# Attention with image tokens: inputs by columns, first heads loaded in the last batch, three units of five turned by the DMA

**Profiler page.** How to read it: one execution, slowest core, us unless ns; L and a number is a source line. 1 busy time by engine, 2 the same in 40 slices (tenths; PEclk the granted TensorE clock), 3 DMA queues, 4 the chain that set the end, 5 groups by cost and what they waited for, 6 DMA issues and landing times.

```text
span 1803.2 us, 48758 instructions
## 1 busy us (share of the span) xinstructions
PE 1736.2 (96%) x14421; PEld 1103.9 (61%) x14421; DVE 1244.6 (69%) x2872; ACT 1182.8 (66%) x2644; POOL 1230.7 (68%) x1414
## 2 busy tenths in 40 slices
PE   4999999599999999999999999999999999999899
PEld 2767666466666666665666666656566666666455
DVE  5445554277777777777777777767677777777684
ACT  2455455477777777777777777777777777777321
POOL 2122212388888888888788888878888888888310
PEclk7999999799999999999999999999999999999999
DMA  5445554734566445445555555465555445553133
GB/s 161 113 139 142 137 144 123 171 68 92 101 103 119 92 91 111 92 91 92 105 92 100 99 121 92 91 106 92 90 90 113 93 91 103 104 96 66 37 103 101
DMA packets 429986, 187.83 MB, mean 104 GB/s; under 512 B 387128, under 2 KB 417472, under 8 KB 429792
## 3 DMA queue, kind: packets, MB, share of 16 engines
q1 hardware_dynamic: 427488, 183.41, 49.4%
q10 hardware_dynamic: 2304, 2.14, 0.4%
HBM read 67.21 MB, written 34.39 MB: 56 GB/s over the span
## 4 chain that ended last, share of the span: by engine, by line
POOL 37%; PE 35%; issue 22%; DVE 3%; POOLq 1%; ACT 1%; DMA 0%; SPq 0%; ACTq 0%; DVEq 0%
POOL probs L586 16%; POOL probs L593 16%; PE bank L1286 13%; PE bank L1429 6%; PE bank L1430 4%; PE bank L1494 3%; POOL reduced L601 2%; POOL wkv L579 2%; PE bank L1344 2%; PE bank L1394 2%; PE bank L1403 1%; PE bank L1495 1%; POOL reduced L600 1%; PE bank L1434 1%; DVE reduced L1017 1%
## 5 line engine op out<-in xcount | busy, mean ns | idle before, releaser
L1429 PE MATMUL bank<-u_sb,late 127*128 127x508 f16 x2560 | 944.0, 375 | 0.0
L1430 PE MATMUL bank<-u_sb,late 127*128 127x508 f16 (+3 forms) x2560 | 761.1, 297 | 0.0
L1090 DVE TENSOR_REDUCE neg_max<-bank 128x1 f32<-128x508 f32 x640 | 439.3, 687 | 342.0 <-PE bank L1394 341.7
L579 POOL TENSOR_TENSOR wkv<-probs,wkv 128x508 f16<-128x508 f32 x320 | 358.8, 1121 | 199.6 <-ACT wkv L816 199.6
L1428 PE MATMUL bank<-v_ring,late 127*128 127x41 f16 x2560 | 468.1, 183 | 4.4 <-DVE late L1105 4.4
L1099 DVE SCALAR_TENSOR_TENSOR probs<-bank,probs 128x508 f32<-128x508 f32 x640 | 432.9, 677 | 4.6 <-PE bank L1430 4.6
L1428 PEld LDWEIGHTS bank<-v_ring,late 127*128 127x128 f16 x2560 | 246.7, 96 | 233.4 <-DVE late L1105 4.5
L593 POOL TENSOR_TENSOR probs<-probs,late 128x508 f32<-128x508 f32 x320 | 368.6, 1152 | 0.0
L586 POOL TENSOR_TENSOR probs<-probs,wkv 128x508 f32<-128x508 f32 x320 | 357.6, 1118 | 0.0
L1429 PEld LDWEIGHTS bank<-u_sb,late 127*128 127x128 f16 x2560 | 247.8, 97 | 166.2 <-issue 1.1
L1394 PE MATMUL bank<-x_sb,work 96*128 96x508 bf16 x640 | 241.8, 378 | 28.2 <-DMA x_sb<-k_parts 12.2
(11 more groups left out here) (166 smaller groups left out, 1803.7 us busy)
## 6 DMA issues: line engine op xcount, KB each, us to landing
x_sb<-k_parts SPq DMA_DIRECT2D x192, 79.4 KB, 3.5
x_sb<-in_x SPq DMA_DIRECT2D x16, 640.0 KB, 5.0
reduced<-in_ctx SPq DMA_DIRECT2D x32, 256.0 KB, 5.1
work<-q_parts SPq DMA_DIRECT2D x32, 240.0 KB, 3.4
u_parts<-u_sb SPq DMA_DIRECT2D x8, 825.5 KB, 4.2
u_sb<-u_parts SPq DMA_DIRECT2D x8, 825.5 KB, 5.4
v_parts<-v_sb SPq DMA_DIRECT2D x8, 820.0 KB, 8.0
v_ring<-v_parts SPq DMA_DIRECT2D x32, 205.0 KB, 3.7
```

Source lines behind the costliest of these rows:

```text
L579: nc.gpsimd.tensor_tensor(rows[:, 1, :, 0:TP], probs[:, j % PROB_RING, :].rearrange("p (k t) -> p k t", k=TT), rows[:, 0, :, 0:TP], ALU.su ...
L1090: nc.vector.tensor_reduce(neg_max[:, j % 4:j % 4 + 1], bank[S_BANK + j % 2][:, 0:T], AX.X, ALU.max, negate=True)\
L1429: nc.tensor.matmul(y, hi_k, u_sb[0:TP, par, GH[k]:GH[k] + T], start=(k == 0), stop=False)
L1430: done = nc.tensor.matmul(y[:, k * TP:T], hi_k, u_sb[0:TP, par, UL[k]:UL[k] + U_COLS[k]], start=False, stop=(k == TT - 1))
```

**Starting point.**

| what | us |
| --- | --- |
| median of three runs | 1802.84 |
| profiled execution, its own time | 1804.91 |
| its span | 1803.2 |
| TensorE busy in the span | 1736.2 (96%) |
| VectorE, ScalarE, GpSimd busy | 1244.6, 1182.8, 1230.7 |
| first Q product on the chain | 31.94 |
| TensorE's wait for the constants of GpSimd, before its first transpose | 15.4 |
| mean of GpSimd's weight of a turned unit (L586), of a plain one (L593) | 1.118, 1.152 |
| transpose by DMA, issue to landing, least, median, most | 2.5, 3.0, 5.7 |

**Computes.**

```python
text_ehs = encoder_hidden_states[:, :-4]          # 508 text tokens
ip_ehs = encoder_hidden_states[:, -4:]            # 4 image tokens
q, k_t, v_t = heads(x @ W_q), heads(text_ehs @ W_k), heads(text_ehs @ W_v)
probs_t = softmax(einsum('bhsd,bhtd->bhst', q, k_t) * Dh ** -0.5)
text_out = einsum('bhst,bhtd->bhsd', probs_t, v_t)
k_ip, v_ip = heads(ip_ehs @ W_k_ip), heads(ip_ehs @ W_v_ip)
qsem = l2norm(einsum('bhst,bte->bhse', probs_t, text_ehs))
sem = einsum('bhsn,...', qsem, l2norm(ip_ehs))    # qsem . ip_n
probs_ip = softmax(q . k_ip * Dh ** -0.5 + 0.5 * sem) * spatial_mask
out = (text_out + probs_ip @ v_ip) @ W_out + b_out + x
```

**Modification.** The host hands over x and ctx transposed (x_cols, ctx_cols) and the image tokens apart; TensorE's transposes of x and ctx go. The 320 rows of x become three tiles of 128, the last 64 rows twice, so the last tile's second part needs no product of its own. Scales come from each column's largest magnitude by one product with ones. Inputs are split one batch ahead, into two buffers, between V and Gram. The first two groups of heads are loaded while the last batch runs. In stage 2 units 0 and 2 of every five are plain and the other three turned; the loops of VectorE, ScalarE and GpSimd hold 20 units instead of 40; the head sums go from GpSimd to VectorE, two units further back, with a ring of ten buffers instead of four.

```diff
-        PAIRS_PER_ROUND = ROUND // 2
+        BODY = ROUND // 2
+        BODIES = UNITS // BODY
+        PERIOD, PLAIN_AT = 5, (0, 2)
...
+        def is_turned(j):
+            return j % PERIOD not in PLAIN_AT
...
-                pe.wait_ge(x_loaded, 16 * (b + 1))
-                for j in XT_JOB:
-                    free(j)
-                for c, (c0, cn) in enumerate(CT):
-                    j = XT_JOB[c]
-                    for s in range(ST):
-                        last = nc.tensor.transpose(bank[j[0]][0:cn, s * P:(s + 1) * P], x_sb[:, 0, s, c0:c0 + cn], ident[:, :])
-                    last.then_inc(bank_filled[j[0]], 1)
-                pe.wait_ge(ctx_loaded, 16 * TT * (b + 1))
-                for e in range(ET):
-                    j = CT_JOB[e]
-                    free(j)
-                    for k in range(TT):
-                        last = nc.tensor.transpose(bank[j[0]][:, k * TP:(k + 1) * TP], ctx_sb[0:TP, k, e * P:(e + 1) * P],
-                                                   ident[0:TP, 0:TP])
-                    last.then_inc(bank_filled[j[0]], 1)
...
+                pe.wait_ge(in_lo_split, 2 * b + 1)
                 for m, (c0, cn) in enumerate(CT):
                     j = Q_JOB[m]
-                    pe.wait_ge(bank_drained[XT_JOB[-1][0]], use(XT_JOB[-1], b))
                     free(j)
+                    third = [(wq[:, 0, NC - 1, c0:c0 + cn], x_b[:, 0, NC - 1, :]),
+                             (wq[0:64, 1, NC - 1, c0:c0 + cn], x_b[0:64, 0, NC - 1, :])]
...
+                free(SCALE_JOB)
+                if last_batch:
+                    pe.sem_inc(bank_filled[SCALE_JOB[0]], 1)
+                else:
+                    pe.wait_ge(sums_ready, 2 * (b + 2))
+                    spread_sums(SCALE_JOB, 0, 2)
...
-        Q_JOB = [(0, 2), (1, 2), (2, 2)]
...
-        G_JOB, GT_JOB = [(4, 3), (5, 3), (6, 3), (7, 4)], (3, 3)
+        Q_JOB = [(0, 1), (1, 1), (2, 1)]
+        K_JOB = [(3, 1), (4, 1), (5, 1)]
+        V_JOB = [(6, 1), (0, 2), (1, 2), (2, 2)]
+        IPS_JOB = (7, 2)
+        G_JOB, GT_JOB = [(3, 2), (4, 2), (5, 2), (6, 2)], (0, 3)
...
+            def column_sums(b):
+
+                dve.wait_ge(x_loaded, 16 * (b + 1))
+                nc.vector.tensor_reduce(col_max[:, ET:IN_TILES], raw_x, AX.X, ALU.max, apply_absolute_value=True).then_inc(stat_step, 1)
+                dve.wait_ge(ctx_loaded, 16 * (b + 1))
+                nc.vector.tensor_reduce(col_max[:, 0:ET], raw_ctx, AX.X, ALU.max, apply_absolute_value=True).then_inc(stat_step, 1)
...
                 for t in range(NC):
                     residual(t)
+                if not last:
+                    column_sums(b + 1)
                 for t in range(NC, 2 * NC):
                     residual(t)
...
+                        make_scales(b + 1, 1 - par)
+                    if k == 2 and not last:
+                        split_x(b + 1, 1 - par)
+                if not last:
+                    split_ctx(b + 1, 1 - par)
...
+            def columns_of(b):
+
+                sp.wait_ge(in_lo_split, 2 * b)
+                apart(sp)
+                load_columns(b)
+
+            def first_heads():
+
+                sp.wait_ge(in_lo_split, 2 * B)
+                sp.wait_ge(parts_saved, 1 + 16 * 2 * NC * (B - 1))
+                sp.wait_ge(v_saved, 1 + 16 * (B - 1))
+                sp.wait_ge(u_saved, 1 + 16 * (B - 1))
+                load_group(sp, 0, 0, 0)
+                load_values(sp, 0, 0, 0)
+                sp.dma_start(u_sb[:, 0, :], u_parts[0]).then_inc(u_loaded, 16)
+                load_group(sp, 0, 1, 1)
+                load_values(sp, 0, 1, 1)
...
-                if (j + T_LEAD) % 2 == 0 and not (last and j + T_LEAD >= ROUND):
+                if not is_turned(j + T_LEAD) and not (last and j + T_LEAD >= ROUND):
                     transposes(rnd, j + T_LEAD)
...
-            def reduce_head(g, slot):
-
-                pool.wait_ge(out_drained, 2 * g + 2)
-                apart(pool)
...
+            TURNED_LAG, PLAIN_LAG = 2, 5
 
             def units(rnd, first):
-                for j in range(ROUND):
-                    if j % 2 == 1:
+                for j in range(BODY):
+                    if is_turned(j):
                         remainder(rnd, j)
-                        if not (first and j < 2):
-                            weigh_odd(rnd, j - 2)
-                    elif not (first and j < 6):
-                        weigh_even(rnd, j - 6)
-                    if j % ST == REDUCE_AT % ST and not (first and j < REDUCE_AT):
-                        reduce_head(ROUND // ST * rnd + (j - REDUCE_AT) // ST, (j - REDUCE_AT) // ST % 2)
+                    if is_turned(j - TURNED_LAG) and not (first and j < TURNED_LAG):
+                        weigh_turned(rnd, j - TURNED_LAG)
+                    if not is_turned(j - PLAIN_LAG) and not (first and j < PLAIN_LAG):
+                        weigh_plain(rnd, j - PLAIN_LAG)
...
+            def reduce_head(g, slot):
+
+                dve.wait_ge(out_drained, 2 * g + 2)
+                apart(dve)
...
             LO_AT = 6
+            REDUCE_AT = LEAD + 3 + ST - 1
```

More of the change, by code:

```diff
@@ L111, in xattn_kernel @@
         vw = sb("vw", [96, B, C], fp32)
-        scale = sb("scale", [P, 4], fp32)
+        scale = sb("scale", [P, 2, 4], fp32)
         kept_scale = sb("kept_scale", [P, B, 2], fp32)
@@ L317, in xattn_kernel @@
         CTX_COL, X_COL, Q_COL, K_COL = range(4)
+        WK_COL, WV_COL, WQ_COL = range(3)
         V_DOWN, SEM_DOWN = 2.0 ** -16, 2.0 ** -13
@@ L336, in need, with __init__, at, kind @@
                 eng.wait_ge(signal, count)
[L338 to L351, removed]
+        def is_turned(j):
+            return j % PERIOD not in PLAIN_AT
+        class Stretch:
+            def __init__(self, units):
+                self.units = units
+                self.turned = [j for j in range(units) if is_turned(j)]
+                self.plain = [j for j in range(units) if not is_turned(j)]
+                assert units % PERIOD == 0 and len(self.turned) % RING == 0 and len(self.plain) % RING == 0
+            def at(self, rnd, j):
+                return rnd + j // self.units, j % self.units
+            def kind(self, j):
+                return self.turned if is_turned(j) else self.plain
+            def nth(self, rnd, j):
+                rnd, j = self.at(rnd, j)
+                return len(self.kind(j)) * rnd + self.kind(j).index(j)
+            def done_before(self, rnd, j, back):
+                own = self.kind(j)
+                n = own.index(j) - back
+                return self.units * (rnd + n // len(own)) + own[n % len(own)] + 1
+            def landed(self, eng, rnd, j, uses_before=0):
+                rnd, j = self.at(rnd, j)
+                need(eng, turned_landed[slot_of(j)],
+                     16 * (len(self.turned) // RING * rnd + self.turned.index(j) // RING + 1 - uses_before))
+        body, full = Stretch(BODY), Stretch(ROUND)
+        def slot_of(j):
+            return body.kind(j % BODY).index(j % BODY) % RING
+        def pair_of(j):
+            return body.kind(j % BODY).index(j % BODY) % 2
         def flat_rows(j):
-            return flat[:, j // 2 % RING]
+            return flat[:, slot_of(j)]
         block = stack.enter_context(nc.Block())
@@ L443, in turns @@
             def turns(rnd, b, half, u_par, first, last):
-                for j in range(1, ROUND, 2):
-                    turn(rnd, j)
+                for j in range(ROUND):
+                    if is_turned(j):
+                        turn(rnd, j)
+                    if first and j == 9:
+                        sp.wait_ge(u_saved, 1 + 16 * B)
+                        sp.dma_start(u_sb[:, 1, :], u_parts[1]).then_inc(u_loaded, 16)
                     n = j // (ROUND // 2)
@@ L495, in _ @@
         def _(pool):
+            nc.gpsimd.memset(ones[:, :], 1.0).then_inc(ones_made, 1)
             nc.gpsimd.memset(ident[:, :], 0.0).then_inc(consts_made, 1)
@@ L617, in _ @@
             units(0, True)
-            with pool.Fori(1, ROUNDS) as rnd:
+            with pool.Fori(1, BODIES) as rnd:
                 units(rnd, False)
-            weigh_odd(ROUNDS, -1)
-            for j in (-6, -4, -2):
-                weigh_even(ROUNDS, j)
-            for g in range(HEADS - 1 - (REDUCE_AT - ST) // ST, HEADS):
-                reduce_head(g, g % 2)
+            for j in range(PLAIN_LAG):
+                if j < TURNED_LAG and is_turned(j - TURNED_LAG):
+                    weigh_turned(BODIES, j - TURNED_LAG)
+                if not is_turned(j - PLAIN_LAG):
+                    weigh_plain(BODIES, j - PLAIN_LAG)
@@ L688, in ip_tokens, with batch @@
                 act.wait_ge(bank_drained[1], ip_use(1))
-            def batch(b, first, last):
-                act.wait_ge(bank_drained[SCALE_JOB[0]], use(SCALE_0, 0) if first else use(SCALE_JOB, b - 1))
-                apart(act)
-                for t in range(IN_TILES):
```

(159 more changed lines are left out.)

483 lines of the change are left out of this document (221 added, 262 removed).

**Forecast.** TensorE was taken to set the pace in both stages; 25 us (batches) + 9 (hole between stages) + 8 (start) + 28 (loops) = 70 us, so 1733 us, range 1714 to 1768 us.

**After the run.** New time over old: 0.9736, so faster.

The kernel took 1757.89 us (median of four runs, 1746.79 to 1761.79) against 1802.49 us before: ratio 0.9736, 95% interval 0.9686 to 0.9785. The gain is 45 us; 70 us were forecast. The fastest of the four runs had a mean granted TensorE clock of 0.989, the other three 0.981.

What follows compares the result with a forecast made beforehand.

Steps and rivals of the forecast that it cites:

- VectorE has room: Stage 2: the head sums leave GpSimd, which must follow TensorE's pace, for VectorE, which has room; no cost was counted.
- the start: Before the first products: they no longer wait for constants, transposes and three passes through scale rows; about 8 us gained.
- Two fp32 transposes of TensorE in five units instead of two and a half: Stage 2 loops: a TensorE transpose costs a unit 0.44 us; fewer save 0.22 us per five units, 28 us in 128 fives.
- The stated danger: Stage 2: GpSimd keeps its 0.61 us wait before each remainder, five units take 10.85 us, total 1844 us; slower 0.06.
- A batch gains 3.6 us: Stage 1: inputs split ahead shrink the 3.7 us gap to about 1.0 us; fewer products and scale jobs help; seven batches 25 us.
- the hole between the stages: TensorE's idle from 336.93 to 349.10 us, loading the first heads; loaded earlier, about 9 of its 12 us go.

**Why the prediction was right in direction and 25 us too optimistic.**

The change made the kernel 45 us faster: 1757.89 us against 1802.49 us, where 1733 us was forecast. The largest part of what was missing is one step: that the head sums, moved to VectorE, would cost nothing because VectorE has room. Next comes TensorE's clock in the first stage, to which the forecast gave no term. That the time still lies inside the stated range of 1714 to 1768 us owes something to the start, which gave more than was forecast.

1. *Two fp32 transposes of TensorE in five units instead of two and a half are worth 0.22 us in five, 28 us in all.* Right. With every second unit turned, loops of 20 and the head sums on GpSimd the kernel took 1768.34 us; with three of five 1734.61 us. That is 34 us. Twenty units without a wait took 40.84 us and 39.95 us in the two traces, 28 us in 640 units; the rest lies at waits of TensorE that come five times in one and twice in the other (15.2 and 11.9 us). GpSimd kept up: even with the head sums on it, it idled 0.29 us before each remainder. The stated danger, that its idle of 0.61 us would stay and GpSimd would set the pace, did not come: the idle time shrank to 0.52 us.

2. *VectorE has room for the head sums.* Wrong, and the main cause of the shortfall. By busy time it had room (69% of the span before). But the copy and the sum, which read and write SBUF, often waited until GpSimd's running instruction had ended: 1.23 us where 0.23 us is usual. Of 160 copies 72 and of 160 sums 45 were drawn out, and each of these ended within 0.1 us after a GpSimd instruction. Once in 20 units that delayed the norm for which TensorE waits. With the sums put back on GpSimd, all else unchanged, the kernel took 1734.61 us: 23 us less, of which 19.5 us lie in the second stage of the two traces. With two one-input reductions of the same length added on VectorE in their place it took 1736.19 us, and all 320 kept their length, though 254 of them ran beside a GpSimd instruction. So it is the wait for GpSimd that costs, not the work. By the Trainium skill, page "SBUF — State Buffer", section "Who interferes with whom", a VectorE instruction with two SBUF inputs contends with a GpSimd instruction that reads SBUF, as does a copy in a two-port mode, and the one that comes second blocks completely. The trace agrees: the sum started 0.03 us after GpSimd's instruction and ended 0.1 us after its end.

3. *A batch gains 3.6 us, seven 25 us.* Right for a batch at full clock, which took 32.6 us, in the trace of a run that left this stage alone, in place of 36.3 us: the gap between batches shrank as forecast, from 3.7 to 1.0 us. But the seven batches of the profiled run gained 15 us. The term left out TensorE's clock: once in each batch it was granted at half (1.2 of 2.4 GHz), for about 3.4 us in six and 6.8 us in the last, which made the Gram products 8.35 us long instead of 6.67. Set against seven batches at full clock this cost about 14 us, in the trace before about 3 us. Part of that is chance: with the same first stage such stretches came seven, five or two times in seven batches in different runs. Each began during the 24 narrow fp32 products of the image scores or just behind them. With the Gram transposes in another bank, so that the 1.0 us of waiting for ScalarE is gone, the kernel took 1744.48 us and three stretches came; as they vary so much without that edit, this does not show that the wait brings them. What decides how many come stays open.

4. *The start gains 8 us, the hole between the stages 9 us.* Measured 11.5 and 7.4 us. TensorE's own hole shrank by 11 us, but another wait took its place: the first heads' loads were issued ahead of the last store of V, which then landed at 316.5 us and held up ScalarE's first exponential. No run put that store first.

5. *Not seen: the size of the loops.* The forecast gave it no term. With loops of 40 put back alone the kernel took 1777.84 us, 20 us more: ScalarE stopped up to 3.0 us in every turn, with 184 packets of instructions in place of 37, and in each of the 14 stops such a packet started 0.4 to 0.6 us after ScalarE went idle. With the pattern of units, the place of the head sums and the loops of 40 as before behind the new first stage it took 1804.76 us, so that nothing of the 34 us won ahead of the second stage was left; with loops of 20, and else the same but for five slots instead of four, it took 1768.34 us. By the Trainium skill, page "Runtime: NRT & Kernel Launch", section "Instruction fetch mechanics", a taken branch to code that is not among the two blocks held forces a fetch first. The waits, the count of packets and their times agree with that; that the kernel before escaped it with loops of the same 40 units (110 packets) would follow from where its code lies, which no run varied.

6. *TensorE's own long waits*, also without a term: at two places, 332 us apart, TensorE waited 6.0 and 5.6 us for nothing that the profile shows, and within each wait the clock fell to half for 6.8 us. Before, there were three such waits behind 380 us, of 2.3 to 3.3 us. By the excess over steady units this cost about 15 us against about 10 us. That they are the turns of TensorE's outer loop fits their distance, 160 units, but was not tested.

The sum: 11.5 + 15.0 + 7.4 + 11.9 - 0.4 = 45 us, in place of 8 + 25 + 9 + 28 = 70 us.

That the kernel with the head sums put back, at 1734.61 us, comes so near to the forecast of 1733 us is partly luck. In its trace the start gave 10.0 us, the seven batches 18.2, the hole 7.4 and all behind it 31.4 us: two terms too large and two too small.

**What to carry to other kernels.**

An engine with idle time is not free for every instruction. Before work goes to VectorE beside a busy GpSimd, look at which instructions it consists of: a copy from SBUF to SBUF and a sum of two SBUF inputs waited here for a whole GpSimd instruction, 1 us more for a sum of 0.23 us, and a reduction of one SBUF input never did. Look at loops by their code too: half as many units per turn was worth 20 us here, though no arithmetic changed. Before a difference in one stage is put down to an edit, compare what the clock did there in other runs of the same code.

**What the runs showed of the hardware that was not expected.**

- VectorE's copy of 128 x 4 and sum of 128 x 80 fp32, SBUF to SBUF, took up to 1.16 and 1.26 us beside GpSimd's 128 x 508 instructions, against 0.16 and 0.23 us undisturbed; one-input reductions, also SBUF to SBUF, were never longer than 0.168 and 0.228 us.
- A loop of 40 units on ScalarE, VectorE and GpSimd cost ScalarE 34.8 us in 14 waits of up to 3.0 us; with 20 units there were none.
- With the same first stage, TensorE's clock fell to half in seven, five or two of seven batches in different runs. A stretch of 3.4 us cost 1.7 us.
